# In the sums of a graph network, VectorE waits for a unit's rows before its one-hots, in place of TensorE's own wait for the rows

## The diff under test

VectorE's wait ahead of a unit's one-hots is now on `rows_ready` and not on `rows_free`. Rows can have landed in a slot only if it had been given back, so the wait for the landing covers the old one. TensorE waits for `onehot_ready` alone, and the wait for `rows_ready`, with the semaphore increment (`alone`) that stood behind it, is gone. The order of all work on each engine, the number of slots and the gathers stay as they were.

```diff
--- before.py
+++ after.py
@@ -1897,8 +1897,6 @@
                     slot = q & (SL - 1)
                     pe.wait_ge(onehot_ready, past(onehot_ready, q + 1))
                     alone(c, pe)
-                    pe.wait_ge(rows_ready, past(rows_ready, q + 1))
-                    alone(c, pe)
                     for k in range(UK):
                         mine = oh[:, ds(slot, 1), k, :].rearrange("p a n -> p (a n)")
                         pe.matmul(acc[:, :], mine, rows[k][:, ds(slot, 1), 0:2 * D].rearrange("p a d -> p (a d)"), start=False, stop=False)
@@ -2137,7 +2135,7 @@
                 with dve.Fori(lo, hi) as e:
                     q = dve.snap(r)
                     slot = q & (SL - 1)
-                    dve.wait_ge(rows_free, past(rows_free, q + 1))
+                    dve.wait_ge(rows_ready, past(rows_ready, q + 1))
                     alone(c, dve)
                     dve.tensor_tensor(oh[:, ds(slot, 1), :, :].rearrange("p a k n -> p (a k) n"),
                                       spread(nodes[i % 2][:, :].unsqueeze(1), [P, UK, P]),
```

## What the kernel has to compute

```python
# x: 6250 x 256; 200,000 edges (src, dst), sorted by dst
msg = x @ M
agg = segment_sum(msg[src], dst)            # the sums
x = x0 + relu(x @ W + agg)                  # x is the layer norm of x0
w = softmax(x @ Wr + br)                    # 8 experts, all used
h = relu(bn1(x @ W1[e])); h = relu(bn2(h @ W2[e])); y += w[e] * (h @ Wo[e] + bo[e])
```

## Baseline

| | before |
|---|---|
| median of 3 runs | 5407.22 us (5405.2 to 5418.94) |
| the profiled execution, its own time | 5434.27 us |
| its span in the profile | 5432.5 us |
| busy in the span: PE / DVE / ACT / POOL | 4018.5 / 2290.8 / 1625.0 / 3436.6 us |
| mean granted TensorE clock | 0.856 of full speed |
| gathers of the last stage: first and last start | 3123.9 and 5382.4 us |

### Its profile

One profiled execution on the slowest core, in us unless ns is written; L12 is line 12 of the kernel. 1 busy time (PEld: TensorE's weight loads), 2 busy tenths in 40 slices (PEclk: granted clock), 3 DMA queues, 4 the chain that ended last, 5 costly groups with the idle time before them and its releaser, 6 DMA issues. The chain is left out here.

```text
span 5432.5 us, 85868 instructions
## 1 busy us (share of the span) xinstructions
PE 4018.5 (74%) x17950; PEld 2681.9 (49%) x17951; DVE 2290.8 (42%) x5853; ACT 1625.0 (30%) x4163; POOL 3436.6 (63%) x3577
## 2 busy tenths in 40 slices
PE   5566676677776677732999448989998988796877
PEld 3355555555555555532666424555555544453534
DVE  5555556655566655664222512323332322222211
ACT  2234444444444444443332501212121211120112
POOL 0577777776666665525222077777777777777774
PEclk8778888888888977855999768999999998897989
DMA  3344443333333333313222665555555555555553
GB/s 96 96 108 108 108 108 106 107 106 97 92 94 93 94 88 84 79 27 128 83 91 83 221 202 157 162 160 158 162 158 159 159 161 160 156 162 158 158 159 109
DMA packets 372947, 678.48 MB, mean 125 GB/s; under 512 B 158034, under 2 KB 225729, under 8 KB 372763
## 3 DMA queue, kind: packets, MB, share of 16 engines
q0 software_dynamic: 201152, 594.94, 39.3%
q1 hardware_dynamic: 136098, 50.25, 3.8%
q10 hardware_dynamic: 35641, 32.63, 1.9%
HBM read 616.23 MB, written 62.24 MB: 125 GB/s over the span
## 5 line engine op out<-in xcount | busy, mean ns | idle before, releaser
L1855 POOL DMA_INDIRECT sums_and_experts_rows<-rows_sums,sums_and_experts_idx x1760 | 1720.6, 978 | 591.7 <-issue 563.3
L590 POOL DMA_INDIRECT attend_bounded_rows<-rows_attention,attend_bounded_idx x1568 | 1484.4, 947 | 806.5 <-issue 635.7
L810 PE MATMUL attend_bounded_accp<-attend_bounded_msg,attend_bounded_oh 128*128 128x260 f32 x3904 | 1232.0, 484 | 347.7 <-DVE attend_bounded_msg L872 347.7
L810 PEld LDWEIGHTS attend_bounded_accp<-attend_bounded_msg,attend_bounded_oh 128*128 128x128 f32 x3904 | 943.6, 248 | 560.6 <-issue 364.7
L1904 PE MATMUL sums_and_experts_accp<-sums_and_experts_rows,sums_and_experts_oh 128*128 x1752 | 688.5, 430 | 395.5 <-SPq L1871 345.0
L2043 ACT ACTIVATE sums_and_experts_hid<-sums_and_experts_up,all_aff 128x512 f32<-128x512 f32 (+1 forms) x416 | 311.2, 752 | 1054.5 <-PE sums_and_experts_up L1945 561.1
L769 ACT ACTIVATE attend_bounded_msg<-attend_bounded_rows,attend_bounded_msg 128x64 f32<-128x64 f32 x1952 | 519.3, 337 | 288.8 <-DVE attend_bounded_msg L869 283.1
L1905 PE MATMUL sums_and_experts_accp<-sums_and_experts_rows,sums_and_experts_oh 128*128 x1752 | 531.3, 303 | 0.0
L1904 PEld LDWEIGHTS sums_and_experts_accp<-sums_and_experts_rows,sums_and_experts_oh 128*128 x1752 | 185.5, 106 | 699.3 <-issue 569.8
L872 DVE TENSOR_TENSOR attend_bounded_msg<-attend_bounded_rows,attend_bounded_weight 128x768 f32<-128x768 f32 x488 | 465.4, 954 | 16.8
L764 ACT ACTIVATE attend_bounded_oht<-attend_bounded_tp 128x512 bf16<-128x512 bf16 x488 | 279.6, 594 | 637.8 <-PE attend_bounded_tp L792 634.7
(11 more groups left out here) (261 smaller groups left out, 3958.1 us busy)
## 6 DMA issues: line engine op xcount, KB each, us to landing
sums_and_experts_rows<-rows_sums,sums_and_experts_idx POOLq DMA_INDIRECT x1760
attend_bounded_rows<-rows_attention,attend_bounded_idx POOLq DMA_INDIRECT x1568
experts_gelu_rows<-slot_rows SPq DMA_DIRECT2D x28, 516.0 KB, 3.8
collect_y<-results POOLq DMA_DIRECT2D x14, 896.0 KB, 7.4
rows_sums<-collect_thirds SPq DMA_DIRECT2D x7, 1344.0 KB, 5.2
src_runs<-src_units SPq DMA_DIRECT2D x438, 2.0 KB
sums_and_experts_own<-turned_rows ACTq DMA_DIRECT2D x53, 128.0 KB, 2.5
rows_attention<-project_rows SPq DMA_DIRECT2D x7, 910.0 KB, 4.4
```

The lines of the kernel that those rows point to most:

```text
L590: pool.indirect_dma_start(rows[u][:, k, :], None, tab, bass.IndirectOffsetOnAxis(ap=idx[u][:, k:k + 1], axis=0)).then_inc(gathered[u][k * ...
L810: last = pe.matmul(accp[:, 0:H * A], oh[u % 2][h][:, k, :], msg[h][:, k, :, :].rearrange("p h a -> p (h a)"), start=(h == 0 and k == 0), s ...
L1855: pool.indirect_dma_start(rows[k][:, u, :], None, tab, bass.IndirectOffsetOnAxis(ap=idx[:, u, k:k + 1], axis=0)).then_inc(gathered[u], 16)
```

## Timing with the edit

The kernel now needs 0.56% more time.

The kernel after takes 5444.72 us (median of 8 runs, 5430.32 to 5459.82), the kernel before 5413.97 us (median of 8, 5401.97 to 5429.9). The ratio is 1.0056, 95% interval 1.0039 to 1.0072: slower by about 31 us.

What follows compares the result with a forecast made beforehand. The prediction took GpSimd's gathers to bound the sums and experts stage. Its terms, -10 us from less stretched gathers and +1 us behind the last gather, sum to -9 us: about 5398 us, range 5382 to 5416.

Steps and rivals of the forecast that it cites:

- GpSimd sets the pace of the stage, TensorE has slack: Sums and experts stage, about 2,310 of 5,432 us: GpSimd's gathers fill 152 to 153 of 200 us; TensorE has 57 spare.
- The wait taken from TensorE brings nothing: TensorE's matmuls in the sums and experts stage: dropping their wait for rows gains nothing, as it is behind the gathers.
- One-hots stretch gathers, and the change turns runs of them into single ones: VectorE's one-hots lengthen GpSimd's gathers, some 60 us in all; the new wait breaks an estimated 150 of 440 into single ones.
- the estimated 150: One-hots on VectorE, out of 440, that the new wait was expected to break from runs ahead into single ones.
- A single set costs 0.09 us, against 0.16 in a run, so 10 us are won: Gather stretch per one-hot: 0.16 us in a run, 0.09 single; 150 at 0.07 us each make 10 us less.
- The term of -10 us: Gain forecast on GpSimd's gathers: an estimated 150 one-hots made single, each stretching gathers by 0.07 us less.
- The strongest way to the other side: Landing-started one-hots always fall mid-gather, stretching it 0.33 us: 25 us, giving 5433 us; slower was given 0.12.
- GpSimd does not feel a slot given back 0.9 us later: Rows' slots return later by 0.69 us and signals, estimated 0.9 us; eight slots hold 40 us, so GpSimd should not feel it.
- One delay behind the last gather, 1 us: End of the sums and experts stage: the later matmul start is paid once, behind the last gather, +1 us.

## Afterwards

### Why the prediction was wrong

**The main cause.** The change made the kernel 30.7 us slower (5444.72 against 5413.97 us) because it moved VectorE's one-hots to the moment ahead of GpSimd's gathers at which they hold them. GpSimd's gathers set the pace of the stage. They took 26.2 us more (1746.8 against 1720.6 us) of the stage's 29.0 us more. One-hots delayed by a further 0.66 us gave 5396.18 us, and one-hots made by four short `tensor_scalar` (0.28 us each, destinations as scalars) in place of one `tensor_tensor` of 0.69 us gave 5377.36 us, with the new wait in place both times.

- *GpSimd sets the pace of the stage, TensorE has slack*: right. TensorE's idle time for rows and one-hots rose from 366.6 to 398.9 us, and with the one-hots later still the kernel was faster, not slower.
- *The wait taken from TensorE brings nothing*: right. With it put back the kernel took 5444.69 us.
- *One-hots stretch gathers, and the change turns runs of them into single ones*: right, and the number of sets was near. (The stretch in all was put at some 60 us against an undisturbed 940 ns; the median is 947 ns, which makes it 54 us.) Gathers that start while one-hots are made take 0.95 us plus the time to their end, less 0.13 us; they went from 203 to 308. Sets of one-hots with no other starting within 1 us of their own start went from 88 to 259, 171 more against the estimated 150.
- *A single set costs 0.09 us, against 0.16 in a run, so 10 us are won*: this step failed. The price was read from one set, which ended 0.21 us into the next gather. The sets started by a landing begin mostly 0.8 to 1.2 us after a gather's start, when the next is due at 1.25: 257 of 438 do so after and 91 before. Such a set ends 0.24 to 0.64 us into the next gather. The gathers on which single sets ran on carried 0.24 us for each set after, and 0.06 before; with sets in runs it was 0.10 and 0.13 us. The term of -10 us measured +26.2 us, and its sign was decided by a phase that the prediction did not work out: rows land in time with the gathers. The trace of before told it. Of 141 times that TensorE waited for rows, 126 waits ended 0.8 to 1.2 us behind the start of a gather, as here at 1.01 us:

```profile
4799.04 0.95 POOL L1855 DMA_INDIRECT sums_and_experts_rows<-rows_sums,sums_and_experts_idx  x1 [0.30 <-issue]
4800.05 0.61 PE L1904 MATMUL sums_and_experts_accp<-sums_and_experts_rows,sums_and_experts_oh 128*128 x1 [2.20 <-SPq L1871]
```

- *The strongest way to the other side, given a chance of 0.12: a single set that the landing starts always falls into the middle of a gather and stretches it by the full 0.33 us, 25 us more, 5433 us*: the direction and nearly the size came true, the working only in part. Sets begun in the middle of a gather cost that gather nothing; they hold the next one if they still run when it starts, by 0.24 us for each single set on average. The measured 30.7 us are more than the 26 of this way.
- *GpSimd does not feel a slot given back 0.9 us later*: too strong. The eight slots run out a few times: the longest wait grew from 1.83 to 4.19 us and the idle time between gathers by 2.8 us. With the one-hots by `tensor_scalar` in both kernels, so that gathers were hardly held, the new wait still showed 7.9 us between medians, which four runs each don't settle.
- *One delay behind the last gather, 1 us*: the time from the last gather's start to the end grew by 2.4 us. With 26.2 and 2.8 this makes 31.4 us between the two profiled executions, against 30.7 between the medians.

### What to carry to other kernels

Where an engine that sets the pace shares an interface with another, ask of a moved wait at which phase of the pace maker the other's work will now start: a wait on the pace maker's own results locks the two together, for good or bad on every unit. Price an overlap from many rows, sorted by phase, and not from one. What helped more here than a better phase (5396.18 us) was another form of the one-hots: in the kernel before, four `tensor_scalar` of 0.28 us with the destination as a scalar of each partition cost VectorE more time than one `tensor_tensor` of 0.69 us, and gave 5369.51 us in place of about 5410. Two things changed there, the length of an operation and its second tensor input, and no run tells them apart.

### What the runs showed of the hardware

- A gather is held by a `tensor_tensor` with two inputs from SBUF that already runs when it starts; it then takes its 0.95 us plus the time to the operation's end, less 0.13 us. Of 511 gathers that met running one-hots (203 before, 308 after) this formula gives 95% to within 8 ns. Operations begun 0.07 us and 0.21 us into a gather cost it nothing, and took their usual 0.69 us themselves; those begun up to 0.03 us ahead of it cost it nothing either.
- The same holds for a `scalar_tensor_tensor` (128x256) with both inputs from SBUF: it took 0.43 us, and a gather begun 0.06 us behind its start took 1.19 us.
- `tensor_scalar` with one tensor from SBUF and scalars of each partition holds gathers in part: of 128x128, 0.28 us long, it held 98 of 148 gathers until its end, by 0.08 us at most, and took 0.30 to 0.35 us itself where it did not. All of these were in the kernel after with its one-hots by four `tensor_scalar`.
- Operations with one input from PSUM held nothing: with the experts' `scalar_tensor_tensor` (128x256) running 0.11 us behind a gather's start, 106 gathers of the kernel after and 126 of the kernel before lay within 2 ns of the median on average.
- A run of one-hots one behind another is cheaper for each than a badly placed single set, since a gather waits for the one that runs and the next then falls into the gather's free part: about 0.13 us for each in runs before, 0.24 us for each single set after.
